# Gate logits from residual rows and centred weights, with the third norm's factor in the exponential

## The chip, the cores and the metric

The kernel runs on one core of one Trainium2 chip. The metric is the device time of one execution in microseconds; the number quoted for a kernel is the median of several executions. A core has five engines that run side by side, each taking its own instructions strictly in program order, and tied to each other only by semaphores: TensorE (PE, matrix products and transposes, its weight loads shown apart as PEld), VectorE (DVE), ScalarE (ACT), GpSimd (POOL) and SyncE (SP, which here only issues DMAs). TensorE writes to PSUM, eight banks of 128 x 512 numbers; the other data lie in SBUF.

## The reference, cut to what matters

The kernel computes one decoder layer on 8 sequences of 256 tokens with 256 features: a retention block, a cross-attention block with 16 heads, and a layer of 16 experts, each after a layer norm without learned scale. The part that the change touches is the entry to the experts:

```python
def _layernorm(x, axis=-1, eps=1e-05):
    m = jnp.mean(x, axis=axis, keepdims=True)
    v = jnp.var(x, axis=axis, keepdims=True)
    return (x - m) / jnp.sqrt(v + eps)

# tokens = _layernorm(x).reshape(-1, 256), E = 16 experts, C = int(1.25 * T / E) = 160
logits = tokens @ gate_w.T
probs = jax.nn.softmax(logits, axis=-1)
expert_idx = jnp.argmax(probs, axis=-1)
mask = jax.nn.one_hot(expert_idx, E, dtype=jnp.int32)
locations = jnp.cumsum(mask, axis=0) - 1        # a token's place in its expert's queue
mask = mask * (locations < C)                   # tokens past the capacity are dropped
```

Each kept token goes through its expert (two products with a relu between them), and the result, times the probability of the chosen expert, is added to the residual row.

## The kernel before

The work is staged. First comes retention, over four pairs of sequences (`PAIRS`), where TensorE and VectorE alternate. Then comes attention with the closing of each sequence, and then the experts, one after the other, as large weight products.

Attention is written as a list of steps T (`STEPS`), twelve per sequence (batch). Every engine walks through the same T in order, and the order of the work within a step is the order of the code. A batch's scores come in its own twelve steps: TensorE makes them (`scores`), VectorE takes their maxima (`maxima`), and the three `SCORE_BANK`s let TensorE run at most three ahead. Twelve steps later the shifted scores, their exponentials on ScalarE (`exps`), the causal mask on GpSimd (`select`) and the sums with the values (`weigh`) follow. Projections of later pairs are ten pieces (`project`, `piece_at`) at fixed steps; their three-part splits go to the score operands through SyncE (the stack transfers, `region_q<-parts` and `region_k<-parts`), which the scores of the next pair wait for.

When a batch's heads are summed, its closing begins, in visits at T = 12 (b + 2) + 3 + late. The tables `PE_VISITS`, `DVE_VISITS`, `ACT_VISITS`, `POOL_VISITS` and `SP_VISITS` give `late` for each visit on each engine. In order:

- Visits 0 and `SECOND`: the head sums of 128 tokens each are transposed (L1110) and divided by the row sums on VectorE (L769, L770, `o_n`). Visit 0 of a batch waits for `slot_ok` of the batch before, since all closings share one PSUM bank (`pair`).
- Visits 1 and 2: transposes, PSUM copy, product with `wo` (L1122), residual sum into `rec` (L779), statistics (L781 to L785, which release `x3_ok`).
- `NORM`: GpSimd makes the factor 1 / sqrt(var + eps) (L444, L445, `rstd3`). SyncE sends the residual rows to the output.
- `APPLY`: VectorE waits for the factor and writes the normalised rows `x3n` (two instructions, L789), then the token numbers into `rec` (L792).
- Visit 3: TensorE transposes `x3n` (L1129), ScalarE copies the result to `x3T`.
- Visit 4: products with the gate weights (L1135), on VectorE the largest logit, its index and the one-hot row `hot` (L798 to L807), on ScalarE the exponentials with the negated maximum as bias (L577).
- Visit 5: TensorE counts the tokens ahead in each expert's queue (L1146 to L1149), waiting for `hot` and the exponentials; VectorE makes the slot numbers (L815 to L821, `slot_ok`), GpSimd scatters the rows into `slots` (L454).

During the last batch TensorE fills its waits with products whose result nobody reads (`stay_warm`, L894), so many per visit as `WARM_VISITS` says. When all rows are scattered, the expert loop loads them from `slots`, normalises them again with the stored mean and factor, and multiplies. The gate weights are transposed on TensorE before retention (L908, copied by L672).

## Time and profile before

| What | us |
|---|---|
| median of 3 runs (465.75 to 467.56) | 465.91 |
| the profiled execution | 464.78 |
| its span, first to last instruction | 463.0 |
| TensorE busy | 412.9 (89%) |
| VectorE busy | 234.8 (51%) |
| GpSimd busy | 159.9 (35%) |
| ScalarE busy | 149.0 (32%) |

The span has three parts: retention and the first projections until about 104 us, attention with the closings until about 290 us, the experts from there on. Busy shares are means over these very different parts, so they say little by themselves; the table of busy time by stretch and the idle time ahead of single lines say more. An idle time is printed as [length <- what ended it]. The granted clock of TensorE is a share of 2.4 GHz; 0.50 is 1.2 GHz.

### The profile page before, as it was taken

The page shows a single profiled execution, that of the slowest core. Times are in us where ns is not written, and L with a number is a line of the kernel's source. Part 1 is how long each engine was busy: PE and PEld are TensorE (multiplying, and loading weights), DVE is VectorE, ACT ScalarE, POOL GpSimd, SP SyncE. Part 2 cuts the span into 40 slices and gives each one's busy share as a digit, 9 for nine tenths or more (in the row PEclk, how much of TensorE's full clock was granted, in tenths as well). Part 3 has the DMA queues.
Part 4 walks back from the last instruction along what each step waited for, and adds up shares of the span by engine and source line. Part 5 has one row for each costly group of instructions (what it writes and reads, how often), then busy time and mean ns, then how long its engine had stood idle before and what let it go on. Part 6 is the DMA issues. An engine that isn't in the chain of part 4 may idle for free.

```text
span 463.0 us, 8780 instructions
## 1 busy us (share of the span) xinstructions
PE 412.9 (89%) x3463; PEld 348.3 (75%) x3482; DVE 234.8 (51%) x627; ACT 149.0 (32%) x309; POOL 159.9 (35%) x236
## 2 busy tenths in 40 slices
PE   6899989797997989997988887799999999899991
PEld 6798568445754776575666677799998999899990
DVE  4779566786669585979784433112111221112310
ACT  1211521253745365635465421012121221121210
POOL 3636641263447344554543521102211112111121
PEclk9999999989998899999999999899999999999997
DMA  7940164465015500470101106695766787656100
GB/s 239 325 113 1 46 177 102 177 168 155 3 48 159 160 26 27 113 203 29 49 18 33 44 21 205 210 373 189 253 219 219 248 299 245 230 205 220 27 16 10
DMA packets 53112, 64.83 MB, mean 140 GB/s; under 512 B 5212, under 2 KB 47981, under 8 KB 53072
## 3 DMA queue, kind: packets, MB, share of 16 engines
q1 hardware_dynamic: 50080, 60.09, 41.5%
q0 software_dynamic: 2304, 3.85, 2.6%
q8 instruction: 28, 0.46, 0.4%
q10 hardware_dynamic: 688, 0.33, 0.3%
q14 instruction: 12, 0.10, 0.1%
HBM read 42.87 MB, written 9.51 MB: 113 GB/s over the span
## 4 chain that ended last, share of the span: by engine, by line
PE 56%; DVE 19%; DMA 10%; issue 6%; POOL 4%; ACT 3%; SPq 2%; DVEq 0%; POOLq 0%; ACTq 0%
PE bank L1207 11%; PE bank L1231 10%; PE bank L1011 4%; DMA region_q<-slots 4%; DMA out_dram<-region_q 3%; PE bank L1122 3%; PE bank L1097 3%; PE bank L1017 2%; PE bank L933 2%; DVE mx L751 2%; PE bank L943 2%; PE bank L1110 2%; PE bank L1076 2%; DVE x3n L789 2%; PE bank L1042 2%
## 5 line engine op out<-in xcount | busy, mean ns | idle before, releaser
L485 POOL DMA_INDIRECT out_dram<-region_q x32 | 29.1, 910 | 137.4 <-DVE region_q L871 132.5
L439 POOL TENSOR_SCALAR_AFFINE_SELECT pT<-pT 128x256 f32<-128x256 f32 (+1 forms) x96 | 47.8, 511 | 54.2 <-ACT pT L558 53.4
L862 DVE TENSOR_SCALAR region_q<-region_q 80x256 f32<-80x256 f32 x32 | 11.7, 406 | 105.5 <-DMA region_q<-slots 104.1
L558 ACT ACTIVATE pT<-bank 128x512 f32<-128x512 f32 x96 | 55.4, 598 | 24.5 <-PE bank L1076 15.5
L504 ACT ACTIVATE region_q<-bank 128x320 f32<-128x320 f32 (+1 forms) x40 | 18.8, 469 | 104.3 <-PE bank L1231 63.6
L751 DVE TENSOR_REDUCE mx<-bank 128x2 f32<-128x512 f32 x64 | 42.6, 681 | 2.7 <-PE bank L1042 2.6
L1231 PE MATMUL bank<-region_q,region_k 128*128 128x160 f32 x256 | 36.4, 300 | 0.0
L1207 PE MATMUL bank<-region_q,region_k 128*128 128x160 f32 x256 | 36.1, 299 | 0.0
L1207 PEld LDWEIGHTS bank<-region_q,region_k 128*128 128x128 f32 x256 | 35.2, 190 | 0.0
L1231 PEld LDWEIGHTS bank<-region_q,region_k 128*128 128x128 f32 x256 | 35.0, 190 | 0.0
L605 ACT ACTIVATE region_q<-bank 128x480 f32<-128x480 f32 (+1 forms) x32 | 16.1, 504 | 55.9 <-PE bank L1207 55.9
L894 PE MATMUL bank<-ones_b 128*128 128x128 bf16 x400 | 29.3, 231 | 1.4 <-POOL seen L368 1.4
L894 PEld LDWEIGHTS bank<-ones_b 128*128 128x128 bf16 x400 | 26.2, 105 | 2.9 <-POOL seen L368 1.4
L504 ACT ACTIVATE oT<-bank 128x256 f32<-128x256 f32 (+1 forms) x40 | 16.9, 424 | 33.1 <-PE bank L1097 28.2
L1097 PE MATMUL bank<-pT,region_v 128*32 128x128 f32 (+1 forms) x512 | 27.4, 332 | 0.0
L747 DVE TENSOR_REDUCE mx<-bank 128x4 f32<-128x512 f32 x32 | 21.7, 679 | 6.6 <-PE bank L1033 6.4
L1042 PE MATMUL bank<-region_k,region_q 96*128 96x256 bf16 x128 | 25.0, 277 | 0.0
L1076 PE MATMUL bank<-region_q,region_k 98*128 98x256 bf16 x128 | 25.0, 276 | 0.0
L430 POOL TENSOR_TENSOR qk<-qk,parts 128x512 f32<-128x512 f32 x16 | 20.0, 1248 | 8.8 <-ACT parts L550 8.8
L454 POOL DMA_INDIRECT slots<-rec,slot_u x16 | 16.5, 1031 | 17.8 <-DVE slot_u L821 13.3
L1097 PEld LDWEIGHTS bank<-pT,region_v 128*32 128x32 f32 x512 | 13.4, 109 | 12.0 <-issue 4.2
L1207 PE MATMUL bank<-region_q,region_w 128*128 128x160 f32 x128 | 19.8, 317 | 0.5 <-ACT region_q L504 0.5
(156 smaller groups left out, 845.1 us busy)
## 6 DMA issues: line engine op xcount, KB each, us to landing
region_k<-in_L_ffn_w_dram SPq DMA_DIRECT2D x16, 1024.0 KB, 7.5
region_w<-in_L_ffn_w_dram SPq DMA_DIRECT2D x8, 1024.0 KB, 7.7
region_v<-in_L_ffn_w_dram SPq DMA_DIRECT2D x8, 1024.0 KB, 6.6
region_q<-parts SPq DMA_DIRECT2D x48, 128.0 KB, 2.5
region_k<-parts SPq DMA_DIRECT2D x48, 128.0 KB, 2.4
slots<-blank SPq DMA_DIRECT2D x1, 2600.0 KB, 16.1
region_q<-slots SPq DMA_DIRECT2D x16, 162.5 KB, 2.5
xs<-in_x_dram SPq DMA_DIRECT2D x4, 512.0 KB, 5.6
```

Source lines behind the costliest of these rows:

```text
L439: pool.affine_select(out=view, in_=view, compare_op=ALU.is_ge, fill=0.0, base=0, pattern=[[0, heads], [1, P]], channel_multiplier=-1).then ...
L485: pool.indirect_dma_start(out=out_rows, out_offset=bass.IndirectOffsetOnAxis(ap=xd[:, e % 3, j, D + 3:REC].bitcast(U32), axis=0), in_=yo[: ...
L504: return act.activation(dst, src, ACT.Copy)
L558: act.activation(pT[:, n % 6, :], bank[2 + n % 2], ACT.Exp, scale=1.0 / D ** 0.5).then_inc(exp_ok, 1)
L747: dve.tensor_reduce(mx[:, b % 2, 0, U * u:U * u + U], SCORE_BANK[n % 3].rearrange("p (h k) -> p h k", h=U), AX, ALU.max).then_inc(s_max, 1)
L751: dve.tensor_reduce(mx[:, b % 2, 1, h:h + 2], SCORE_BANK[n % 3].rearrange("p (h k) -> p h k", h=2), AX, ALU.max).then_inc(s_max, 1)
L894: pe.matmul(bank[7][:, 0:P], ones_b[:], ones_b[:], start=True, stop=True)
L1042: last = pe.matmul(dst[:, i * S:(i + 1) * S], qst[0:KS, p % 2, h, o + P:o + S], kst[0:KS, p % 2, h, o:o + S], start=False, stop=(i == 1), ...
L1076: last = pe.matmul(dst[:, i * S:(i + 1) * S], kst[:, p % 2, h, o:o + P], qst[:, p % 2, h, o:o + S], start=True, stop=True)
L1097: last = pe.matmul(dst, lhs, rhs, start=(kt_ == 0), stop=(kt_ == 1), skip_group_check=True)
L1207: last = pe.matmul(bank[1 + f // 3][:, (f % 3) * CAP:(f % 3 + 1) * CAP], w1_s[e % WR][:, k, f * P:(f + 1) * P], xdT[:, k, :], start=(k == ...
L1231: last = pe.matmul(bank[4][:, k * CAP:(k + 1) * CAP], w2_s[e % WR][:, f, k * P:(k + 1) * P], hT[:, f, :], start=(f == 0), stop=(f == FT - ...
```

## The change

A row's mean doesn't matter for a product with weights whose own mean over the features has been taken away, and a positive factor of the row doesn't change which logit is largest. So the gate products now take the residual rows as they are, with centred gate weights. The normalising `x3n` and its visit are gone. VectorE copies the unscaled logits out of PSUM; maxima and indices read this copy. The factor enters only the exponentials, as scale, and as a multiplication of their bias. The counting products no longer wait for the exponentials, but the step behind them on VectorE still does. The token numbers are written behind `hot`.

The transposes of the rows wait for `rows3_ok`, set by the residual sum; in the old order they waited for `x3n`. Visits 3, 4 and 5 stand one or two steps sooner on each engine, and the last batch has 15 in place of 35 idle products ahead of visit 3. Centring takes three VectorE instructions in the first pair's retention; the gate weights are transposed behind the first scores, and the first retention products wait for their copy, since it lies in their bank.

In the diff `act`, `dve` and `pe` are ScalarE, VectorE and TensorE; `turn_gates` holds the two transposes of L908, now of the centred weights, behind a wait for `centred_ok`.

```diff
-        x3n = sb("x3n", [P, 2, D])
+        logits = sb("logits", [P, 2, E])
...
                 if v == 4:
-                    act.wait_ge(hot_ok, b + 1)
+                    act.wait_ge(bias_ok, b + 1)
+                    act.wait_ge(rstd3, b + 1)
                     for q in range(2):
-                        act.activation(gexp[:, q, :], pair[:, q, 0:E], ACT.Exp, bias=gsm[:, 1, q:q + 1],
+                        act.activation(gexp[:, q, :], logits[:, q, :], ACT.Exp, bias=gsm[:, 1, q:q + 1],
+                                       scale=rec[:, b % 2, q, D + 1:D + 2],
                                        accum_out=gsm[:, 2, q:q + 1]).then_inc(gexp_ok, 1)
...
+            def centre_gates():
+                dve.wait_ge(wv_in, 16 * 2)
+                link(dve.bn_stats(gw_st[:], gw_s[:]))
+                link(dve.bn_aggr(gw_mv[:], gw_st[:]))
+                dve.tensor_scalar(gw_c[:], gw_s[:], gw_mv[:, 0:1], None, ALU.subtract).then_inc(centred_ok, 1)
...
                 decayed(p)
+                if p == 0:
+                    dve.wait_ge(gwT_pe, 1)
+                    dve.tensor_copy(gwT[:].rearrange("p k e -> p (k e)"), bank[2][:, 0:KD * E]).then_inc(gwT_ok, 1)
...
-                    link(dve.tensor_tensor(rec[:, r, :, 0:D], pair[:, :, 0:D], xs[:, 2 * b:2 * b + 2, :], ALU.add))
+                    dve.tensor_tensor(rec[:, r, :, 0:D], pair[:, :, 0:D], xs[:, 2 * b:2 * b + 2, :], ALU.add
+                                      ).then_inc(rows3_ok, 1)
+                    dve.wait_ge(rows3_ok, b + 1)
...
-                if v == APPLY:
-                    dve.wait_ge(rstd3, b + 1)
-                    for q in range(2):
-                        last = dve.tensor_scalar(x3n[:, q, :], rec[:, r, q, 0:D], rec[:, r, q, D:D + 1],
-                                                 rec[:, r, q, D + 1:D + 2], ALU.subtract, ALU.mult)
-                    last.then_inc(x3n_ok, 1)
-                    dve.tensor_copy(rec[:, r, :, D + 3:REC].bitcast(U32),
-                                    cst[:, C_TOK + 2 * b:C_TOK + 2 * b + 2].rearrange("p (q a) -> p q a", a=1))
                 if v == 4:
                     dve.wait_ge(e5_pe, b + 1)
+                    link(dve.tensor_copy(logits[:], pair[:, :, 0:E]))
...
-                    dve.tensor_scalar(gsm[:, 1, :], top[:, :, 0], -1.0, None, ALU.mult)
...
+                    dve.wait_ge(rstd3, b + 1)
+                    dve.scalar_tensor_tensor(out=gsm[:, 1, :], in0=top[:, :, 0], scalar=-1.0,
+                                             in1=rec[:, r, :, D + 1], op0=ALU.mult, op1=ALU.mult).then_inc(bias_ok, 1)
+                    dve.tensor_copy(rec[:, r, :, D + 3:REC].bitcast(U32),
+                                    cst[:, C_TOK + 2 * b:C_TOK + 2 * b + 2].rearrange("p (q a) -> p q a", a=1))
...
             def retain(p):
                 if p >= 1:
                     pe.wait_ge(x1_ok, TPP * p)
+                else:
+                    pe.wait_ge(gwT_ok, 1)
...
                 if v == 3:
-                    pe.wait_ge(x3n_ok, b + 1)
+                    pe.wait_ge(rows3_ok, b + 1)
                     for q in range(2):
                         for k in range(KD):
-                            last = pe.transpose(pair[:, q, k * P:(k + 1) * P], x3n[:, q, k * P:(k + 1) * P], ident)
+                            last = pe.transpose(pair[:, q, k * P:(k + 1) * P], rec[:, b % 2, q, k * P:(k + 1) * P],
+                                                ident)
...
                 if v == 5:
                     pe.wait_ge(hot_ok, b + 1)
-                    pe.wait_ge(gexp_ok, 2 * b + 2)
...
                 scores1(p)
+                if p == 0:
+                    turn_gates()
...
-NORM, APPLY, SECOND = 6, 7, 8
-PE_VISITS = {0: 4, SECOND: 5, 1: 6, 2: 8, 3: 12, 4: 13, 5: 15}
-DVE_VISITS = {0: 4, SECOND: 5, 2: 8, APPLY: 9, 4: 13, 5: 15}
-ACT_VISITS = {1: 6, 3: 11, 4: 14}
-POOL_VISITS = {NORM: 9, 5: 18}
-SP_VISITS = {3: 12}
+NORM, SECOND = 6, 7
+PE_VISITS = {0: 4, SECOND: 5, 1: 6, 2: 8, 3: 10, 4: 12, 5: 14}
+DVE_VISITS = {0: 4, SECOND: 5, 2: 8, 4: 12, 5: 14}
+ACT_VISITS = {1: 6, 3: 10, 4: 13}
+POOL_VISITS = {NORM: 9, 5: 17}
+SP_VISITS = {3: 11}
...
-WARM_VISITS = {0: 15, SECOND: 20, 1: 15, 2: 15, 3: 35, 4: 15, 5: 15}
+WARM_VISITS = {0: 15, SECOND: 20, 1: 15, 2: 15, 3: 15, 4: 15, 5: 15}
```

## Rows read from the trace of the kernel before

**Rows 1.** Stretches: length; busy (count) of PE, PEld, DVE, ACT, POOL; granted clock; DMA.
```profile
223.00:241.00 18.00, 15.25 (x174) 11.07 (x175) 14.43 (x44) 9.31 (x22) 8.37 (x16) 1.00 0.10 33
...
241.00:259.00 18.00, 15.35 (x189) 11.22 (x188) 9.84 (x34) 9.53 (x22) 8.54 (x17) 1.00 0.09 32
...
259.00:272.00 13.00, 11.49 (x151) 8.75 (x149) 5.03 (x24) 5.89 (x15) 4.93 (x10) 1.00 0.11 39
...
345.00:380.00 35.00, 34.11 (x261) 33.63 (x260) 7.80 (x19) 7.09 (x15) 5.45 (x6) 1.00 0.71 236
```

**Rows 2.** Groups by line and shape, VectorE, 104 to 297 us: busy, mean ns | idle before.
```profile
L789 DVE TENSOR_SCALAR x3n<-rec 128x256 f32<-128x256 f32 x16 | 10.1, 674 | 6.4 <-POOL rec L445 6.4
```

**Rows 3.** Groups by line and shape, TensorE, 104 to 297 us.
```profile
L1110 PE MATMUL bank<-cst,oT 128*128 128x128 f32 x64 | 10.5, 289 | 6.6 <-DVE slot_u L821 5.8 <-DVE o_n L770 0.8
...
L1129 PE MATMUL bank<-cst,x3n 128*128 128x128 f32 x32 | 5.0, 280 | 4.0 <-DVE x3n L789 4.0
...
L1146 PE MATMUL bank<-hot,before_b 128*128 128x16 bf16 x16 | 1.8, 170 | 4.1 <-ACT gexp L577 2.1 <-DVE hot L807 1.1 <-issue 0.9
```

**Rows 4.** Timeline, last closing: start, duration, engine, line, operation, [idle before <-releaser].
```profile
278.29 2.12 PE L894 MATMUL bank<-ones_b 128*128 128x128 bf16 x35
...
278.49 0.69 DVE L779 TENSOR_TENSOR rec<-bank,xs 128x512 f32<-128x512 f32 x1 [3.43 <-PE bank L1122]
...
280.69 0.47 SPq L291 DMA_DIRECT2D region_v<-in_L_ffn_w_dram  x1
...
281.40 0.74 DVE L789 TENSOR_SCALAR x3n<-rec 128x256 f32<-128x256 f32 x2 [1.15 <-POOL rec L445]
...
285.57 0.19 DVE L807 TENSOR_TENSOR hot<-cst,gsm 128x32 bf16<-128x32 f32 x1
...
286.52 0.17 PE L1146 MATMUL bank<-hot,before_b 128*128 128x16 bf16 x1 [1.07 <-DVE hot L807]
...
286.91 0.17 DVE L816 TENSOR_TENSOR ahead<-bank,hot 128x32 f32<-128x32 f32 x1
...
287.41 0.15 DVE L819 SCALAR_TENSOR_TENSOR gsm<-gsm 128x2 f32<-128x2 f32 x1
```

**Rows 5.** Timeline, closing of batch 0 and the start of the next.
```profile
134.35 1.88 DVE L789 TENSOR_SCALAR x3n<-rec 128x256 f32<-128x256 f32 x2 [0.58 <-POOL rec L445]
...
146.52 0.17 PE L1146 MATMUL bank<-hot,before_b 128*128 128x16 bf16 x1 [2.10 <-ACT gexp L577]
...
148.27 1.09 PE L1110 MATMUL bank<-cst,oT 128*128 128x128 f32 x4 [0.38 <-DVE slot_u L821]
...
150.21 3.43 PE L1017 MATMUL bank<-wv_s,cT 128*128 128x256 f32 x8
...
153.48 0.60 PE L1110 MATMUL bank<-cst,oT 128*128 128x128 f32 x4
```

**Rows 6.** Busy time by stretch, behind that closing; columns as in the first group.
```profile
147.00:153.50 6.50, 6.12 (x23) 4.55 (x21) 4.09 (x14) 2.48 (x5) 4.15 (x5) 0.51 0.55 146
```

**Rows 7.** Timeline, closing of batch 4 and the start of the next.
```profile
229.75 1.13 DVE L789 TENSOR_SCALAR x3n<-rec 128x256 f32<-128x256 f32 x2 [0.59 <-POOL rec L445]
...
237.44 0.63 PE L1110 MATMUL bank<-cst,oT 128*128 128x128 f32 x4 [1.26 <-DVE slot_u L821]
...
238.88 0.66 PE L1110 MATMUL bank<-cst,oT 128*128 128x128 f32 x4 [0.26 <-DVE o_n L770]
```

**Rows 8.** Timeline, closings of batches 5 and 6 and the starts behind them.
```profile
249.48 0.66 PE L1129 MATMUL bank<-cst,x3n 128*128 128x128 f32 x4 [1.05 <-DVE x3n L789]
...
255.60 0.63 PE L1110 MATMUL bank<-cst,oT 128*128 128x128 f32 x4 [1.00 <-DVE slot_u L821]
...
272.11 0.63 PE L1110 MATMUL bank<-cst,oT 128*128 128x128 f32 x4 [0.26 <-DVE slot_u L821]
```

**Rows 9.** Timeline, TensorE at the gate weights.
```profile
8.63 0.29 PE L908 MATMUL bank<-cst,gw_s 16*128 16x16 f32 x2 [0.41 <-DMA gw_s<-in_L_ffn_gate_w_dram]
```

**Rows 10.** Timeline, GpSimd, first scatter issue of batch 2.
```profile
200.48 1.07 POOL L454 DMA_INDIRECT slots<-rec,slot_u  x1 [0.18 <-issue]
```

**Rows 11.** The scatters into `slots` (L454), all 16: from issue to landing.
```profile
DMA to landing us min/median/max: 2.3/2.7/3.6
```

More of the change, by code:

```diff
@@ L95, in decoder_layer @@
         gw_s = sb("gw_s", [E, D])
+        gw_st = sb("gw_st", [E, 6])
+        gw_mv = sb("gw_mv", [E, 2])
+        gw_c = sb("gw_c", [E, D])
         gwT = sb("gwT", [P, KD, E])
@@ L709, in retention @@
                     stats2(p - 1)
+                if p == 0:
+                    centre_gates()
                 dve.wait_ge(v_pe, 2 * p + 2)
@@ L785, in visit @@
                     dve.bn_aggr(rec[:, r, 1, D:D + 2], st3[:, 1, :]).then_inc(x3_ok, 1)
[L786 to L793 removed]
                 if v == 4:
                     dve.wait_ge(e5_pe, b + 1)
+                    link(dve.tensor_copy(logits[:], pair[:, :, 0:E]))
                     for q in range(2):
[L798 removed]
+                        dve.max(top[:, q, :], logits[:, q, :]).then_inc(dve_c, 1)
                     chain[0] += 2
@@ L801, in visit @@
                     for q in range(2):
-                        dve.max_index(topi[:, q, :], top[:, q, :], pair[:, q, 0:E]).then_inc(dve_c, 1)
+                        dve.max_index(topi[:, q, :], top[:, q, :], logits[:, q, :]).then_inc(dve_c, 1)
                     chain[0] += 2
-                    dve.tensor_scalar(gsm[:, 1, :], top[:, :, 0], -1.0, None, ALU.mult)
                     dve.wait_ge(dve_c, chain[0])
@@ L905, in _, with turn_gates @@
                 last.then_inc(wT_pe, 1)
-            pe.wait_ge(wv_in, 16 * 2)
-            for k in range(KD):
-                last = pe.transpose(bank[2][:, k * E:(k + 1) * E], gw_s[:, k * P:(k + 1) * P], ident[0:E, 0:E])
-            last.then_inc(wT_pe, 1)
+            def turn_gates():
+                pe.wait_ge(centred_ok, 1)
+                for k in range(KD):
+                    last = pe.transpose(bank[2][:, k * E:(k + 1) * E], gw_c[:, k * P:(k + 1) * P], ident[0:E, 0:E])
+                last.then_inc(gwT_pe, 1)
             def turn_rows(p):
@@ L1160, in _ @@
                 scores1(p)
+                if p == 0:
+                    turn_gates()
                 if p == FIRST_PROJECTED:
```

7 lines of the change are left out of this document (2 added, 5 removed).

## The prediction

> **What bounds the kernel now.** I read the busy table by stretches first. From 345 us on TensorE is busy 34.11 of 35 us, so there a delay or a gain from earlier is passed on unchanged to the end. In the attention part that is not so: in 223 to 241 us TensorE is busy 15.25 of 18 us, in 241 to 259 us 15.35 of 18, in 259 to 272 us 11.49 of 13 [rows 1]. VectorE comes close behind in the first of them (14.43 of 18) and falls to 9.84 and 5.03 in the other two [rows 1]. So the second question was where TensorE's missing 15% goes, and the groups by line answer it: over 104 to 297 us it stood idle 6.6 us ahead of the transposes that open a closing (mostly for `slot_u` of the batch before), 4.0 us ahead of the transposes of `x3n`, 4.1 us ahead of the counting products [rows 3]. These 14.7 us are all in the closing steps, the part the change touches. On VectorE the same chain costs the two `x3n` instructions (10.1 us for 16, so 1.27 us a closing) and 6.4 us of standing still for GpSimd's power ahead of them [rows 2]; the engine runs in order, so score maxima queue behind that.
>
> Two places weigh more than the rest. After the last batch nothing else is left to do, and the closing is a bare chain [rows 4]. And in the first closing TensorE idles 2.10 us for the exponentials, starts at 146.52, and from 147 to 153.5 us has a granted clock of 0.51, which is the lower of its two levels (1.2 of 2.4 GHz) [rows 5, 6].
>
> **The tail (last batch).** The residual sum ends at 278.49 + 0.69 = 279.18; the second `x3n` ends at 281.40 + 0.74 = 282.14 [rows 4]. The statistics, GpSimd's factor and `x3n` lie between. Now the transposes wait for the residual rows alone, so these 2.96 us leave the path; statistics and factor run beside transposes, PSUM copy and logits. The 35 idle products that TensorE is given ahead of them last from 278.29 for 2.12 us [rows 4]; 15 take 0.91, to 279.20, so they hold nothing up; all 35 would have cost 1.2 us. Added: one VectorE copy of 128x32 out of PSUM; an instruction of that size and source takes 0.17 us [rows 4], and the next one waits for its end. I take 0.20 (between 0 and 0.4). Behind `hot` (ends 285.57 + 0.19) the exponentials came first, then the counting products (from 286.52), then VectorE's steps (the second of them at 286.91) [rows 4]; now products and exponentials run side by side, while a 128x2 multiplication by the factor, 0.15 us like its kind [rows 4], comes ahead of the exponentials. That saves the products' 0.3 less 0.15, and with the links 0.15 to 0.3; I take 0.2. Sum: -2.96 + 0.2 - 0.2, about -3.0.
>
> Against it: the scatter into `slots` would start some 3 us sooner. SyncE issues two weight loads right after the last statistics, at 280.69 [rows 4], and these don't come sooner against the residual sum, so the scatter meets their end. Landings of such scatters span 2.3 to 3.6 us [rows 11], so the meeting costs 0 to 1.3; I take 0.5 and keep **-2.5** (-1.7 to -3.0).
>
> The Trainium skill (DMA: Bandwidth & Descriptors, Queues, rings and completion order) says that each DMA engine serves the queue rows with work in turn, a packet at a time, so a scatter under a weight load is interleaved with it, not put behind it. That the slowest landing was 3.6 us agrees; by that rule the tail gives -1.7 to -3.0, and no worse.
>
> **The copy of the logits.** The maxima and indices read SBUF from now on. A 128x2 instruction out of SBUF takes 0.15 us, the 128x32 one out of PSUM 0.17 [rows 4]; the larger size alone can make that difference, so I credit nothing for the source.
>
> The Trainium skill (VectorE: DVE Perf Modes, The TRN2 errata) puts 62 cycles between the two sources, 65 ns; for the four instructions that would be an estimated 0.26 us a closing, and would pay for the copy. The two rows show no such difference, and the measurement decides.
>
> **First closing (batch 0).** VectorE stands still for 0.58 us ahead of `x3n`, which takes 1.88 here [rows 5], and has no other pause of note. Both go; copy and waiting for the logits (their products now stand behind a projection piece on TensorE) put back some 0.7; the logits' steps stand one step earlier in the list, so one score maximum of 0.68 falls behind them. `slot_u` comes about 2.4 us sooner, the opening transposes of the next batch move from 148.27 to about 145.8. TensorE's wait of 2.10 us then breaks into pieces of half a microsecond, and I expect the full clock: the value projection then takes little more than half of its 3.43 us, and VectorE's normalised heads become the last to arrive, near 148.9. The second transposes start there, not at 153.48 [rows 5, 6]: **-4.5**. With the half clock still there it would be about -2.5; if all idle time went, -5.5.
>
> **Batches 1 to 4.** VectorE paces these (14.43 us busy of 18, and maxima behind it). In batch 4 it loses 1.13 + 0.59 us to `x3n` [rows 7], in the mean of all eight 1.27 + 0.80 [rows 2]. Against that stand the copy with its wait (0.3) and a new kind of wait: VectorE now stops for the logits at that step, in program order with score maxima behind it, and TensorE's scores can run only three ahead of those. I put it at 0.3 us (batches 3, 4) to 1.1 us (batches 1, 2, where projections stand ahead of the logits). Batch 1 then gains nothing, batches 2 to 4 about 1.0 each. The wait for `slot_u` at 237.44 (1.26 us) shrinks, but the next transposes, at 238.88, wait for VectorE's two `o_n` and now for two maxima more [rows 7]: that is what is late next, and why I don't book the full 1.26 + 0.26. **-3.0** (-6 to +1).
>
> **Batches 5 and 6.** No scores are left, VectorE is half idle, and the chain's waits are TensorE's own loss: 18 - 15.35 = 2.65 us and 13 - 11.49 = 1.51 us [rows 1], of which 1.05 for `x3n` and 1.00 for `slot_u` in batch 5, 0.26 for `slot_u` in batch 6 [rows 8]. With the transposes two steps after the sum, the logits two further on, and counting that doesn't wait for exponentials, I book 2.3 and 1.4: **-3.7** (-2.5 to -4.2).
>
> **Start.** The transposes of the gate weights (0.29 us at 8.63, at a time when TensorE waits for data [rows 9]) move behind the first scores, where it is busy; their PSUM copy moves ahead of the first retention products, which now wait for it. **+0.2** (0 to +0.5). The three centring instructions, each over 16x256 or less and so shorter than the residual sum's 0.69 us [rows 4], fall where VectorE waits for values, and the copy behind them isn't asked for until retention; without that cover they would cost at most 2.1 us, once.
>
> **Queues that are passed.** On GpSimd the scatter comes one step earlier, which in batches 0 and 2 puts it ahead of the last projection remainder (it ran behind it before, at 200.48 [rows 10]). Two issues of 1.07 us hold that up by some 2.4 us with the gap between them. VectorE asks for the remainder only after the second heads and a value copy, so I book nothing; the price if it is late is up to 2.4 us at each of two boundaries. SyncE's output of the rows still stands ahead of the same stack transfers: nothing.
>
> **Sum.** -2.5 - 4.5 - 3.0 - 3.7 + 0.2 = -13.5. The profiled run took 464.78 us (span 463.0 and 1.78 around it), 1.13 below the median of 465.91. So 451.3 on its scale, and 465.91 - 13.5 = **452.4**.
>
> **Rivals.**
> - The half clock stays or comes up elsewhere. For it: gaps of half a microsecond to 1.5 us remain, and a stretch like 147 to 153.5 costs about half of 6.5, 3.2 us [rows 6]. Against: waits of 1.0 to 1.3 us left the clock at 1.00 [rows 1, 7, 8]. Then 452.4 + 3.2 + up to 2 = 455.5 to 457.5.
> - The waits only change their names: TensorE waits for `hot` and `o_n` as it did for `x3n`, VectorE for logits. Batches 0 to 4 then give 1 us in all, tail and batches 5, 6 stay: 465.9 - 1 - 6.2 + 0.2, about 459. VectorE's load speaks for it, the 1.7 us it sheds in each closing against it.
> - All closing waits go [rows 3], and the low clock with them: 14.7 less some 3 that lie in the tail, 3.2 for the clock, 2.5 to 3.0 for the tail, so 17 to 18 us: 448.
> - The change does not reach the path outside the tail: 465.9 - 2.5 = 463.4 to 465, no change within the bound.
> - Slower: VectorE, stopped for the logits, holds the maxima; three score banks fill; TensorE idles 2.1 us and falls to the low clock as in batch 0 [rows 5, 6], 5.3 us each time. It decides from where that wait is some 2 us longer than what VectorE sheds (1.7). In two further closings, with batch 0 unmended and the tail and the light batches gained: 465.9 + 10.6 - 6.2 = 470.3.
>
> **Chances.** Forecast (449.5 to 455) 0.58, low clock 0.15, changed names 0.10, all waits gone 0.08, hidden 0.05, slower 0.04. The range takes in the first four with their ends: 447 to 459.5. About 0.5%, 2.3 us, is what a measurement of this kernel can tell from no change: faster 0.91, within it 0.05, slower 0.04.
>
> **What would show it.** Right: in the last closing the transposes start within 0.1 us of the residual sum's end; no granted clock near 0.5 around the first closing; TensorE's idle time for `slot_u` below 3 us in all; batches 5 and 6 together 3 to 4 us shorter. Wrong: long waits of VectorE for the logits, a low clock at a new place, scatter landings above 4 us, or waits for the stack transfers above 2 us at the batch boundaries.

## The result and the profile after

The changed kernel takes **460.22 us** (median of 4 runs, 457.94 to 460.49). The kernel before, run beside it, takes 466.68 (4 runs, 465.75 to 467.56). The ratio is 0.985, with a 95% interval of 0.981 to 0.989: faster by 6.5 us, where 13.5 were forecast and 447.0 to 459.5 was the range. A later group of runs on one chip gave the changed kernel 461.93 (12 runs) at a ratio of 0.989 (0.985 to 0.993). The profiled execution took 460.49 us (span 458.7). Ratios, here and below, leave disturbed executions out and medians don't, so the two can differ by some tenths of a per cent.

The light batches did what was forecast. Busy time by stretch, changed kernel; columns as in [rows 1]:

```profile
147.00:153.50 6.50, 5.93 (x53) 4.19 (x52) 6.04 (x19) 2.85 (x5) 4.62 (x6) 1.00 0.72 195
161.90:168.70 6.80, 5.78 (x38) 4.56 (x43) 2.07 (x3) 2.98 (x5) 2.34 (x5) 0.51 0.12 40
213.00:216.80 3.80, 3.80 (x31) 2.48 (x28) 1.89 (x3) 2.39 (x4) 1.27 (x3) 0.55 0.15 51
223.00:241.00 18.00, 16.30 (x184) 12.17 (x183) 14.52 (x44) 10.03 (x24) 9.21 (x18) 1.00 0.09 32
241.00:259.00 18.00, 16.16 (x206) 12.09 (x206) 10.79 (x39) 10.35 (x23) 9.79 (x18) 1.00 0.10 33
```

The first line answers [rows 6]: the first closing has the full clock now. The last two show TensorE at 16.3 and 16.2 of 18 us, against 15.25 and 15.35 [rows 1]. The second and third lines are new: the granted clock falls to half at 162 and at 213 us, where the kernel before had it at 1.00 throughout (from 154 to 217 us):

```profile
154.00:217.00 63.00, 57.47 (x568) 42.26 (x577) 51.21 (x135) 34.41 (x76) 28.21 (x48) 1.00 0.32 92
```

The groups of TensorE say what stands ahead of these two places (104 to 297 us; columns as in [rows 3]):

```profile
L1129 PE MATMUL bank<-cst,oT 128*128 128x128 f32 x64 | 10.1, 280 | 3.3 <-DVE o_n L786 2.5 <-DVE slot_u L836 0.6
L1052 PE MATMUL bank<-region_k,region_q 96*128 96x128 bf16 x100 | 9.9, 222 | 9.1 <-DMA region_k<-parts 7.0 <-issue 1.7 <-DVE mrow L776 0.3
L1148 PE MATMUL bank<-cst,rec 128*128 128x128 f32 x32 | 5.8, 313 | 0.0
L1165 PE MATMUL bank<-hot,before_b 128*128 128x16 bf16 x16 | 1.9, 176 | 3.5 <-DVE hot L817 3.5
```

The closing waits fell from 14.7 us [rows 3] to 6.8 us: `slot_u` from 5.8 to 0.6, the transposes of the rows from 4.0 to nothing, the counting products from 4.1 to 3.5. But the first scores of a pair (L1052; L1033 before) wait 7.0 us for the stack transfers, in three waits (1.75, 2.96 and 2.32); before it was 3.4 us (1.35, 1.00 and 1.07):

```profile
L1033 PE MATMUL bank<-region_k,region_q 96*128 96x128 bf16 x100 | 9.7, 219 | 5.5 <-DMA region_k<-parts 3.4 <-issue 1.7 <-DVE mrow L760 0.3
```

That is 3.6 us of the eight that were gained, and the low clock comes on top. The first of the three waits belongs to the second pair and lies ahead of every scatter; the other two are called the first and the second boundary below (third and fourth pair).

The table sets it out by place. A row is the distance from the start of one residual sum (L779, now L795) to the next, so row "k to k+1" holds the closing of batch k and the start of the next pair's scores, if there is one. The runs with letters are explained below.

| us | before | changed | forecast of the difference | measured | A: scatter ahead in before | B: old steps | D: fills first | E: fills first, scatter behind | F: E, longer fill |
|---|---|---|---|---|---|---|---|---|---|
| start to first sum | 131.45 | 133.99 | +0.2 | +2.54 | 136.82 | 137.97 | 131.66 | 133.82 | 136.28 |
| 0 to 1 | 30.24 | 26.01 | -4.5 | -4.23 | 30.25 | 26.99 | 26.01 | 25.62 | 25.62 |
| 1 to 2 | 20.48 | 24.89 | 0 | **+4.41** | 20.49 | 21.07 | 23.81 | 21.13 | 20.43 |
| 2 to 3 | 26.13 | 25.21 | -1.0 | -0.92 | 26.14 | 25.14 | 25.21 | 24.89 | 24.88 |
| 3 to 4 | 18.55 | 20.99 | -1.0 | **+2.44** | 20.97 | 18.94 | 19.39 | 18.02 | 18.14 |
| 4 to 5 | 18.56 | 17.22 | -1.0 | -1.34 | 18.56 | 19.67 | 17.21 | 17.21 | 17.21 |
| 5 to 6 | 16.89 | 14.77 | -2.3 | -2.12 | 16.89 | 16.07 | 14.77 | 14.78 | 14.77 |
| 6 to 7 | 16.19 | 14.74 | -1.4 | -1.45 | 16.20 | 15.70 | 14.73 | 14.73 | 14.73 |
| last sum to end | 184.51 | 180.88 | -2.5 | -3.63 | 181.38 | 181.45 | 181.01 | 183.40 | 179.94 |

The columns "before" to "F" are single profiled executions. Five of the seven rows of the closings are right within 0.35 us. Two are wrong, by 4.4 and 3.4 us, and they are the rows that hold one of these two boundaries. Here is the first one in the timeline of the changed kernel (start, duration, engine, line, [idle before <-releaser]):

```profile
150.53 1.23 POOL L458 DMA_INDIRECT slots<-rec,slot_u  x1 [0.19 <-issue]
152.07 0.99 POOL L458 DMA_INDIRECT slots<-rec,slot_u  x1 [0.30 <-issue]
153.06 1.20 POOL L434 TENSOR_TENSOR qk<-qk,parts 128x512 f32<-128x512 f32 x1
154.29 1.19 DVE L736 CAST parts<-qk 128x512 bf16<-128x512 f32 x1 [0.86 <-POOL qk L434]
155.51 0.77 DVE L737 TENSOR_TENSOR parts<-qk,parts 128x512 bf16<-128x512 f32 x1
...
162.93 0.63 PE L1052 MATMUL bank<-region_k,region_q 96*128 96x128 bf16 x4 [2.96 <-DMA region_k<-parts]
...
212.39 0.39 PE L1052 MATMUL bank<-region_k,region_q 96*128 96x128 bf16 x4 [2.32 <-DMA region_k<-parts]
```

GpSimd issues the scatter of batch 0 at 150.53 and comes to the last projection remainder only at 153.06. VectorE waits 0.86 us for it, and its cast takes 1.19 us beside GpSimd's next instruction, where one alone takes 0.42. SyncE sends the last six transfers from 156.31 on, one every 0.6 us, and TensorE, which was ready at 159.97, gets them at 162.93. Then it runs at half clock to 168.7. The last line is the other boundary.

### The profile page after: what moved, and what is told of

It reads as the page before. It is cut to its first block, busy times and chain, and to the rows that moved or that the text cites. A ratio compares the mean times of both kernels' runs of the same rounds, so it can differ in the third digit from the quotient of the medians.

```text
span 458.7 us, 8743 instructions
## 1 busy us (share of the span) xinstructions
PE 412.0 (90%) x3443; PEld 349.6 (76%) x3462; DVE 228.4 (50%) x622; ACT 152.2 (33%) x309; POOL 159.6 (35%) x236
## 4 chain that ended last, share of the span: by engine, by line
PE 64%; DVE 14%; DMA 5%; POOL 5%; issue 5%; SPq 4%; ACT 2%; DVEq 0%; POOLq 0%; ACTq 0%
PE bank L1228 15%; PE bank L1252 14%; SPq L311 4%; PE bank L1030 3%; PE bank L1116 3%; PE bank L1141 2%; DVE mx L767 2%; PE bank L909 2%; PE bank L950 2%; PE bank L960 2%; DMA region_k<-parts 2%; PE bank L1095 2%; PE bank L1155 2%; PE bank L1240 1%; PE bank L1061 1%
## 5 line engine op out<-in xcount | busy, mean ns | idle before, releaser
L508 ACT ACTIVATE region_q<-bank 128x320 f32<-128x320 f32 (+1 forms) x40 | 18.8, 470 | 102.9 <-PE bank L1252 63.6
L909 PE MATMUL bank<-ones_b 128*128 128x128 bf16 x380 | 27.0, 227 | 1.4 <-POOL seen L372 1.4
L909 PEld LDWEIGHTS bank<-ones_b 128*128 128x128 bf16 x380 | 24.1, 103 | 2.9 <-POOL seen L372 1.4
L1052 PE MATMUL bank<-region_k,region_q 96*128 96x128 bf16 x128 | 12.7, 222 | 9.2 <-DMA region_k<-parts 7.0
```

What stands on the lines that cost most here:

```text
L508: return act.activation(dst, src, ACT.Copy)
L909: pe.matmul(bank[7][:, 0:P], ones_b[:], ones_b[:], start=True, stop=True)
```

## The experiments

Each ratio is against the kernel before, run in the same group on the same chip; the medians of the kernel before there were 469.97, 468.38, 469.42 and 471.32 us, so that medians are compared within a group, and ratios across groups.

**Scatter behind the remainder.** The change's own GpSimd visit is put back.

```diff
-POOL_VISITS = {NORM: 9, 5: 17}
+POOL_VISITS = {NORM: 9, 5: 18}
```

> The changed kernel with GpSimd's last visit put back from 17 to 18 steps behind, so that the scatter again stands behind the last projection remainder. Queue theory (the scatter ahead of the remainder makes VectorE wait 0.86 and 0.77 us, the last stack transfers are issued some 2 us later, and TensorE idles 2.96 and 2.32 us at the two batch boundaries and falls to the low clock behind each): both waits for region_k fall to about 1.1 us, no granted clock of 0.5 at 162 to 169 nor at 213 to 217 us, and the time falls by 5 to 7 us, to 453 to 455. Rival (TensorE arrives sooner than before and SyncE's twelve transfers are the limit whatever stands ahead of them): the waits stay above 2 us and the time moves by less than 1 us.

Measured: 454.26 us (6 runs, 451.49 to 458.34), ratio 0.969 (0.961 to 0.978). The time agrees with the queue theory, and so does the second boundary (a wait of 1.02 us, clock 1.00, step 3 to 4 of 18.29 us). The first boundary doesn't: it waited 2.93 us in the profiled run, with the low clock behind it and a step 1 to 2 of 25.27 us, although GpSimd was done at 151.6 and VectorE at 154.65. One transfer of SyncE's was in the way (those issued in 154.6 to 155.6 us; duration min/median/max in ns):

```profile
L311 SPq DMA_DIRECT2D region_k<-parts x1: 1800/1800/1800, 154.7 to 154.7; - x1
```

It took 1.80 us where the others take 0.60. Such long issues (1.2 to 2.0 us) come up one to three times among the stack transfers of every profile, of either kernel: one at 66 to 70 us in twelve of the fourteen, the others at changing places. So this wait needed runs that repeat it (the two pairs below).

**The changed kernel once more.** No edit.

> The changed kernel itself once more, beside the others of this group. It gives the spread of its own places from one execution to the next. Theory of the queue: the waits for region_k at the second and fourth batch are again 2.3 to 3.3 us and both steps behind them again 3 to 5 us longer than in the kernels with the scatter behind the remainder; the median is 459 to 461. If these waits were chance, one or both are near 1 us here.

Measured: 461.93 us (12 runs), ratio 0.989 (0.985 to 0.993). The waits are 2.85 and 2.42 us at the two boundaries, the steps behind them 23.66 and 21.10 us, each with the low clock: not chance. (The expected median was 459 to 461.)

**Scatter ahead in the kernel before (A).** The one number, put into the kernel before.

```diff
-POOL_VISITS = {NORM: 9, 5: 18}
+POOL_VISITS = {NORM: 9, 5: 17}
```

> The kernel before with nothing changed but GpSimd's last visit, from 18 to 17 steps behind. The prediction booked this at nothing because VectorE came late to the remainder. Theory: that cover was the slow first closing itself (TensorE at the low clock, VectorE waiting 2.82 us for it at 154.1), so at the first boundary nothing changes here (wait for region_k 1.0 to 1.2 us), while at the second one, where the clock is full, the wait rises from 1.07 to 2 to 3 us with a low clock behind it: 1 to 4 us slower in all. Rival (the remainder is never late, whatever the scatter does): the same time within 0.5 us. Rival (it is late at both): 5 to 7 us slower.

Measured: 469.40 us (12 runs), ratio 1.006 (1.001 to 1.011), so 0.5 to 5 us slower, 2.8 in the middle. The steps of the table stay at those of the kernel before to 0.02 us, all but one: step 3 to 4 goes from 18.55 to 20.97. The rows of both boundaries (first boundary, then the second):

```profile
157.82 1.19 POOL L430 TENSOR_TENSOR qk<-qk,parts 128x512 f32<-128x512 f32 x1
160.80 0.42 DVE L720 CAST parts<-qk 128x512 bf16<-128x512 f32 x1
...
167.72 0.38 PE L1030 MATMUL bank<-mask_b,ident_b 128*128 128x512 bf16 x1 [0.69 <-DMA region_k<-parts]
...
206.76 1.20 POOL L430 TENSOR_TENSOR qk<-qk,parts 128x512 f32<-128x512 f32 x1
207.99 0.61 DVE L720 CAST parts<-qk 128x512 bf16<-128x512 f32 x1 [0.48 <-POOL qk L430]
...
215.40 0.38 PE L1030 MATMUL bank<-mask_b,ident_b 128*128 128x512 bf16 x1 [1.74 <-DMA region_k<-parts]
```

The theory holds, with a second wait somewhat shorter than the 2 to 3 us expected. At the first boundary the remainder is late too (done at 159.01), but VectorE asks only at 160.80, because it stood waiting for TensorE, which runs at half clock there. The slow first closing was the cover. At the second boundary there is no such cover: VectorE waits 0.48 us, the scores wait 1.74, and the granted clock of 217 to 221 us is 0.60.

**Idle products at the start, alone and with the scatter put back.** The changed kernel's profile had TensorE idle for 4.99 us ahead of the first rows and the low clock behind that (0.56 over 11 to 18.8 us).

```diff
+            for _ in range(60):
+                pe.matmul(bank[3][:, 0:P], ones_b[:], ones_b[:], start=True, stop=True)
             for p in range(PAIRS):
                 turn_rows(p)
```

> The changed kernel with 60 products whose result nobody reads, given to TensorE ahead of the transposes of the first normalised rows (about 3.5 us of the 4.99 us in which it stands idle there). Clock theory (with the gate transposes gone from this place, the idle time is unbroken and the clock is granted at half from 11 to 18.8 us): clock 1.00 there, the fold products take 2.0 instead of 3.6 us, the first fold product starts at 16.5 to 17 instead of 18.9 us, and the time falls by 2 to 3 us. Rival (VectorE's four normalising instructions are what is late, 4.04 instead of 2.32 us for the four, and the clock adds little): clock mended, but under 1 us gained.

> Both edits at once: scatter behind the remainder, and 60 products ahead of the first rows. If the two causes are all that separated the forecast from the measured time, the gains add: 7 to 10 us, to 450.5 to 453.5, and the time stands at the forecast of 452.4 within 2 us. If something else is missing (or the gain of one is taken back at the next wait), it ends at 455 to 458.

Measured: 460.87 us (6 runs), ratio 0.985 (0.977 to 0.992), for the products alone, 454.48 us, 0.973 (0.965 to 0.981), for both. Neither came to what was expected (2 to 3 us of gain; 450.5 to 453.5 us). The clock theory of the start falls: in the first run the eight products of L939 still took 3.47 us at a partly low clock, in the second 1.99 at full clock, with the same idle products ahead, and neither gained a time that can be told. In this pair only the scatter differs, though, and it is worth 6.4 us by the medians (5.4 by the ratios). Its two waits are 2.58 and 2.14 us ahead of the remainder, 0.71 and 0.72 behind it.

**What the start depends on (C, D).** Run A above has the old order of the gate transposes, and its first rows are late as well. So the start was looked at by its instructions. GpSimd's two fills of `region_v` are moved to a place where GpSimd waits for data; C is this edit in the kernel before, D in the changed one, E with the scatter at 18 besides.

```diff
+            va_heads = va.rearrange("p a t h w -> p (a t h) w")
+            pool.memset(va_heads[:, :, DH + 1:VW], 0.0).then_inc(ones_ok, 1)
+            pool.memset(va_heads[:, :, DH:DH + 1], 1.0).then_inc(ones_ok, 1)
             norm1(0)
...
-            va_heads = va.rearrange("p a t h w -> p (a t h) w")
-            pool.memset(va_heads[:, :, DH + 1:VW], 0.0).then_inc(ones_ok, 1)
-            pool.memset(va_heads[:, :, DH:DH + 1], 1.0).then_inc(ones_ok, 1)
```

> The kernel before with GpSimd's two fills of region_v moved ahead of its first norm, where GpSimd waits for data. In the profile of before the four normalising instructions of VectorE took 2.32 us and in the five profiles since, one of them with the old order of the gate transposes, 4.0 to 4.3 us, because one of the four stood still as long as GpSimd worked (its subtraction of 1.3 and its fill of 1.7 us). Theory (the start is a matter of that overlap and not of the change): with the fill gone, the four take 2.3 to 2.6 us in this run too, the first fold product starts at 15.3 to 15.7 us, no granted clock of 0.5 before 20 us, and the time is as that of the kernel before in its quick start, some 2 to 3.5 us below its median of the same chip. Rival (the late rows have another cause): 4 us again and no gain.

> The same edit in the changed kernel, scatter still ahead of the remainder. Theory of the overlap: first fold product at 15.2 to 15.8 us as in the kernel before, so the gate transposes that moved away were worth at most 0.3 us there; 2.5 to 3.5 us below the changed kernel, 457 or less. Rival (without the gate transposes the idle time of some 3 us ahead of the first rows is enough for the low clock): rows ready at 10.8 us, but a granted clock of 0.5 behind them, first fold product at 17 to 18 us, and a gain of under 1.5 us. In either case the waits for region_k at the second and fourth batch stay at 2 to 3 us.

> Scatter behind the remainder and the fills first: both causes away, no extra products. If start and boundaries were all that separated the forecast from the measured time: 451 to 453.5. The difference to the kernel before with the fills first is then the change without its two side effects: forecast -13.5 us less the 0.2 of the start. If something else is missing, 454.5 to 457, and that difference is 8 to 10 us.

Measured: C 465.81 us (12 runs), ratio 0.995 (0.991 to 0.999); D 458.83 (6 runs), 0.982 (0.976 to 0.987); E 455.00 (6 runs), 0.973 (0.967 to 0.978). D missed its 457, and C the full clock and the first fold product (L933; L950 in the changed kernel) at 15.3 to 15.7 us. The four normalising instructions of VectorE (min/median/max in ns), in A, in the changed kernel and in E:

```profile
L636 DVE TENSOR_SCALAR region_q<-xs,mv,rstd x4: 407/410/3249, 8.4 to 9.4; 128x256 f32<-128x256 f32 x4
```

```profile
L642 DVE TENSOR_SCALAR region_q<-xs,mv,rstd x4: 408/448/2990, 8.4 to 11.9; 128x256 f32<-128x256 f32 x4
```

```profile
L642 DVE TENSOR_SCALAR region_q<-xs,mv,rstd x4: 402/410/1454, 8.5 to 10.5; 128x256 f32<-128x256 f32 x4
```

Three take 0.41 us and one stands still beside GpSimd: 3 us with the fills there, 1.4 without them. In the profile of the kernel before it was 1.35, since there the instruction got through behind GpSimd's subtraction and ahead of most of its fill (done at 10.85 us; the fill ran from 10.64 to 12.48). So the profile that the forecast rested on had the lucky start, and A, C and D show that the change has no part in it. With rows in time the first fold product starts at 16.31 us in C, 15.33 in D and 17.07 in E. The low clock still comes or stays away there, with the gate transposes (C: 0.66 over 11 to 16 us) and without them (D: 1.00), so it isn't theirs either. Nor is the start all of that row: by the first residual sum the profiles lie between 131.45 and 138.18 us, also with the fills first (131.66 to 136.28), and they roughly follow the wait ahead of the second pair's scores, 1.3 us in the quickest and 3.5 in the slowest, with the low clock behind it in seven of thirteen. No scatter runs yet at that point.

The Trainium skill (SBUF — State Buffer, Who interferes with whom) says that such an instruction of VectorE can need a port pair that it shares with GpSimd, and stands still for the whole of a GpSimd instruction that came first. These rows agree, except that two GpSimd instructions in a row, 1.31 and 1.70 us, were waited for as one.

D and E again differ in the scatter alone, by 3.8 us. First scores of the third and fourth pair in D:

```profile
160.87 0.63 PE L1052 MATMUL bank<-region_k,region_q 96*128 96x128 bf16 x4 [3.24 <-DMA region_k<-parts]
208.99 0.39 PE L1052 MATMUL bank<-region_k,region_q 96*128 96x128 bf16 x4 [2.33 <-DMA region_k<-parts]
```

and in E, where the first of the two has one long issue of SyncE's (1.52 us) ahead of it:

```profile
161.32 0.39 PE L1052 MATMUL bank<-region_k,region_q 96*128 96x128 bf16 x4 [1.92 <-DMA region_k<-parts]
206.40 0.39 PE L1052 MATMUL bank<-region_k,region_q 96*128 96x128 bf16 x4 [0.97 <-DMA region_k<-parts]
```

E missed its expected 451 to 453.5; against C it gains 10.8 us by the medians and 10.3 by the ratios, where the forecast without its start is 13.7. In its profile the last row of the table is the longest of all with the new closing, 183.40 us.

**Old steps, new arithmetic (B).** Visits 3, 4 and 5 at their old places on every engine.

```diff
-PE_VISITS = {0: 4, SECOND: 5, 1: 6, 2: 8, 3: 10, 4: 12, 5: 14}
-DVE_VISITS = {0: 4, SECOND: 5, 2: 8, 4: 12, 5: 14}
-ACT_VISITS = {1: 6, 3: 10, 4: 13}
-POOL_VISITS = {NORM: 9, 5: 17}
-SP_VISITS = {3: 11}
+PE_VISITS = {0: 4, SECOND: 5, 1: 6, 2: 8, 3: 12, 4: 13, 5: 15}
+DVE_VISITS = {0: 4, SECOND: 5, 2: 8, 4: 13, 5: 15}
+ACT_VISITS = {1: 6, 3: 11, 4: 14}
+POOL_VISITS = {NORM: 9, 5: 18}
+SP_VISITS = {3: 12}
```

> The changed kernel with the old late numbers for visits 3, 4 and 5 on every engine (12, 13, 15 on TensorE, 13 and 15 on VectorE, 18 on GpSimd): the new arithmetic alone. If the gain comes from the work and waits taken away (the two normalising instructions and the factor's wait), it is within 1 us of the changed kernel with its scatter at 18 (454 to 455). If the sooner steps carry it: TensorE waits for slot_u longer, batches 5 and 6 take 2 to 3 us more (steps of 15.5 to 17 instead of 14.8 us), the first closing keeps some of its low clock, and the time is 457 to 461.

Measured: 464.26 us (12 runs), ratio 0.994 (0.991 to 0.998), slower than either range expected. So the work and the waits that are taken away are worth only some 0.6% by themselves. The first closing is the exception: row 0 to 1 falls from 30.24 to 26.99 us, with the full clock, at the old places. The other six rows take 116.6 us together, 116.8 before and 110.2 in F. TensorE's groups (104 to 300 us) show why:

```profile
L1129 PE MATMUL bank<-cst,oT 128*128 128x128 f32 x64 | 10.4, 287 | 10.5 <-DVE slot_u L836 9.7 <-DVE o_n L786 0.8
L1165 PE MATMUL bank<-hot,before_b 128*128 128x16 bf16 x16 | 1.8, 174 | 0.9 <-DVE hot L817 0.9
```

The 4.0 us for `x3n` and most of the 4.1 for the exponentials are gone, and `slot_u` is waited for 9.7 us instead of 5.8 [rows 3]. The waits changed their names. Only the sooner steps turn them into time. Whether the old arithmetic would leave room for these steps is not shown: no run has the new places alone.

**The end: more idle products, weights later.** F is E with more idle products ahead of the first expert; G puts the weight loads of the second expert behind the loads of the slots besides.

```diff
-WARM_SLOTS = 120
+WARM_SLOTS = 170
```

```diff
-            load_w(1)
...
             for e in range(3):
                 load_x(e)
+            load_w(1)
             load_w(2)
```

> Scatter behind the remainder, fills first, and 170 in place of 120 idle products ahead of the first expert's transposes. In the six profiles with the new closing TensorE stands idle 3.7 to 4.3 us there (2.2 in the two of the old one) and is granted the low clock behind it in each, for 3 to 7 us; the sooner slots leave the idle products too short. Theory (the tail gives back in low clock part of what the closing gains): 50 products more fill 2.9 us, the idle time falls to about 1 us, the clock is 1.00 behind it, the stretch from the end of the last residual sum to the end of the kernel shrinks from 179.3 to 182.7 us to about 177, and the time falls by 2 to 4 us to 451 to 453. Rival (the low clock comes whatever TensorE does there, or costs little, since weights and rows arrive late): under 1 us.

> As the run with 170 idle products, and the two weight loads of the second expert are issued behind the loads of the slots instead of 5 us ahead of the last scatter. In the changed kernel 2.3 us lie between the end of the second scatter's issue and the first load from slots, in the kernel before 1.4 us. Theory (the scatter, now sooner, meets more of these weight loads): with them away the gap falls to 1.4 us or less, the first transposes start 0.8 to 1 us sooner against the residual sum, and the time falls by about as much if the second expert's weights still come in time. Rival (the scatter's landing does not depend on them): gap unchanged at 2.1 to 2.8 us.

Measured: F 452.51 us (6 runs), ratio 0.970 (0.964 to 0.975); G 452.32 (6 runs), 0.972 (0.967 to 0.977). The first transposes and products of the experts, in the changed kernel and in F:

```profile
293.32 0.79 PE L1219 MATMUL bank<-cst,region_q 80*128 80x80 f32 x4 [3.92 <-DVE region_q L877]
294.64 6.41 PE L1228 MATMUL bank<-region_q,region_w 128*128 128x160 f32 x32 [0.53 <-ACT region_q L508]
```

```profile
288.10 0.49 PE L1219 MATMUL bank<-cst,region_q 80*128 80x80 f32 x4 [1.66 <-DVE region_q L877]
289.12 4.61 PE L1228 MATMUL bank<-region_q,region_w 128*128 128x160 f32 x32 [0.53 <-ACT region_q L508]
```

The idle time is cut and the low clock gone, and the 32 products take 4.61 us, not 6.41. From the last residual sum to the end it is 179.94 us, where the seven profiles with 120 idle products lie between 179.96 and 183.40 (mean 181.2), and the three with 170 (F, G and the last run below) have 180.2 in the mean. So it is worth about 1 us, which the spread of the times alone would not show; the expected 2 to 4 were not reached. In G the second scatter's issue ends 1.38 us ahead of the first load from `slots` (2.31 in the changed kernel, 1.37 before), as the collision theory says, and the first transposes start 13.78 us behind the residual sum's end (14.81 and 16.48). But the end comes no sooner:

```profile
309.87 0.50 PE L1219 MATMUL bank<-cst,region_q 80*128 80x80 f32 x4 [1.97 <-DVE region_q L877]
```

The rows of the fourth expert are late now, by 1.97 us, and the next ones by 0.65. G is no better than F.

**Idle products at the boundaries.** F with 25 products ahead of the wait for the stack transfers.

```diff
                 if n % (6 * NU) == 0:
+                    if n > 0:
+                        pe.wait_ge(m_ok, b)
+                        stay_warm(25)
                     pe.wait_ge(stack_in[p], STACKED)
```

> As the run with 170 idle products, and at the start of each later pair's scores 25 idle products (some 1.5 us) ahead of the wait for the stack transfers, of which the first boundary took 1.3 to 3.5 us from one execution to the next, with the low clock behind most waits above 2 us. Theory (what a late transfer costs is mostly the low clock that follows on the idle time): the idle time at the three boundaries falls below 2 us, clock 1.00 behind each, the time falls by 1 to 2 us to 450.5 to 451.5 and spreads less. Rival (the clock is not the price, or the products only push the scores back where the transfers were in time): 452.5 to 454.

Measured: 451.53 us (6 runs, 449.72 to 453.11), ratio 0.964 (0.958 to 0.970). No transfer was late in the profiled run and the clock was 1.00 at all three boundaries, but steps 1 to 2 and 3 to 4 took 21.07 and 18.92 us, more than in F (20.43 and 18.14): where transfers are in time, the products push the scores back. Against F that is inside the spread, so inconclusive. Both are faster than the kernel before and the changed one.

## Why the prediction was wrong, step by step

**The step that failed** is "Queues that are passed". It named the scatter ahead of the last remainder and its price, up to 2.4 us at each of two boundaries, and then booked nothing, because VectorE asks for the remainder late. Two things were wrong. No row was shown for that lateness, and in the trace of before it is long only at the first boundary. There VectorE stood 2.82 us for TensorE, which ran at the half clock that the same forecast meant to remove. Kernel before, VectorE at the first boundary, then GpSimd's remainder and VectorE at the second:

```profile
154.12 0.26 DVE L769 RECIPROCAL rden<-bank 128x16 f32<-128x16 f32 x1 [2.82 <-PE bank L1110]
155.41 0.41 DVE L720 CAST parts<-qk 128x512 bf16<-128x512 f32 x1
...
198.79 1.15 POOL L430 TENSOR_TENSOR qk<-qk,parts 128x512 f32<-128x512 f32 x1
202.02 0.42 DVE L720 CAST parts<-qk 128x512 bf16<-128x512 f32 x1
```

With the low clock went the cover (A: step 1 to 2 unchanged while the clock is low; changed kernel: +4.41). At the second boundary there never was enough: the remainder ended at 199.94, VectorE asked at 202.02, and two issues of 1.07 us with a gap, 2.4 by the forecast's own figure, don't fit between.

The price was too small too where the low clock followed. Step 3 to 4 takes 17.98 to 18.57 us with the scatter behind (five profiles with the new steps), 19.39 and 19.40 with it ahead and the full clock (D, and the run with idle products alone), 20.97 to 21.10 with it ahead and the low clock (A and both profiles of the changed kernel): some 1.2 us for the late transfers and 1.6 more for the clock. Step 1 to 2 takes 22.00 us with the scatter ahead and the full clock and 23.66 to 24.89 with the low clock, against 20.13 to 21.13 behind (25.27 once, with the long issue).

Scatter behind against scatter ahead, all else equal, measured 3.8 us (D, E) and 6.4 us (the pair with idle products). These are half to four fifths of the 7.8 us by which the forecast missed. From the first residual sum to the last, four profiles with the scatter ahead take 141.9 us in the mean, five with it behind 137.1, 4.7 less; the kernel before took 147.0, and the forecast of these rows is 135.8. With the scatter put back the ratios are 0.969, 0.973 and 0.973; the forecast was 452.4 of 465.91, 0.971. The total agrees better than its terms, and that is in part luck: the tail came short (below), and the profile on which the terms were sized had the quickest start of all fourteen.

The Wrong signs at the prediction's end named this case, waits for the stack transfers above 2 us with a low clock at a new place. All four Right signs came true as well; none of them looked at the queues. The rival of a half clock that "comes up elsewhere" is what happened at 162 and 213 us, where the rows came out 4.4 and 3.4 us above the forecast, more than the 3.2 to 5.2 it was given. The changed names' 459 lies near the measured 460.2 by chance: there the first closing would have gained little, and it gained 4.2.

**First closing.** Right, mechanism included: -4.23 against -4.5, with the full clock, and VectorE's normalised heads as the last to arrive ahead of the second transposes. They start 17.36 us behind the residual sum's start, 22.03 before:

```profile
151.35 0.66 PE L1129 MATMUL bank<-cst,oT 128*128 128x128 f32 x4 [0.19 <-DVE o_n L786]
```

**Batches 1 to 4.** The closings are right in sum once the scatter is behind: F against before is -0.05, -1.25, -0.41 and -1.35, together -3.1 against -3.0. **Batches 5 and 6** are right: -2.12 and -1.45 against -2.3 and -1.4. What the forecast did not see is that the gains of batches 1 to 6 hang on the steps. It credited removed instructions and waits; B shows them worth little alone there. "The waits only change their names" was the right rival for that half of the change.

**The tail.** The chain is right. In the last closing:

```profile
277.82 0.69 DVE L795 TENSOR_TENSOR rec<-bank,xs 128x512 f32<-128x512 f32 x1 [3.43 <-PE bank L1141]
...
278.56 0.66 PE L1148 MATMUL bank<-cst,rec 128*128 128x128 f32 x4
...
282.40 0.18 PE L1165 MATMUL bank<-hot,before_b 128*128 128x16 bf16 x1 [0.58 <-DVE hot L817]
...
282.45 0.40 ACT L582 ACTIVATE gexp<-logits,gsm,rec 128x16 f32<-128x16 f32 x1 [2.60 <-DVE gsm L821]
...
284.18 0.16 DVE L836 TENSOR_TENSOR slot_u<-gsm 128x2 uint32<-128x2 f32 x1
285.13 1.07 POOL L458 DMA_INDIRECT slots<-rec,slot_u  x1 [4.44 <-DVE slot_u L836]
286.51 0.97 POOL L458 DMA_INDIRECT slots<-rec,slot_u  x1 [0.30 <-issue]
```

The transposes start 0.05 us behind the sum's end (278.51), and `slot_u` is done 5.83 us behind it instead of 8.58: -2.75, where -3.0 was booked. The meeting with the weight loads cost 0.9 us, not 0.5 (2.31 us from the second issue's end to the first load, 1.37 before; the last two scatters landed in 3.45 and 3.21 us, 2.51 and 2.28 before, and in G in 2.45 and 2.29). Over the seven profiles of the new closing with 120 idle products it cost 0.8 to 2.5 us, where the forecast stopped at 1.3. What failed is the end of the sum. The stretch from the last sum to the end fell by 3.63 in the two profiles, but the kernel before was unlucky there: A and C, with the old closing, have 181.4 and 181.5 us against its 184.51, and the seven profiles of the new closing lie between 179.96 and 183.40, 181.2 in the mean. The three old ones have 182.5 in the mean, so the tail gave about 1 us, not 2.5, and next to nothing if the longest is left out. The number of idle products ahead of the first expert stayed that of the old chain; with the rows sooner TensorE stands idle for 3.7 to 5.3 us (0.5 to 2.3 in the three old ones) in these seven profiles and drops to the low clock in each. Two of the three old ones have a low clock around there too, so this is a part of the account only. F shows 1 us coming back. And G shows that an earlier first expert is not passed on to the end: "passed on unchanged", read from one busy stretch [rows 1], holds only as far as the loads of the next rows keep up.

**The start.** +2.54 against +0.2, but not the change's: the same lateness is in A, where the start is untouched. The forecast's 131.45 was the quickest of fourteen profiles.

**The copy of the logits.** Right to credit nothing for the source: the pair of maxima takes 0.25 us out of SBUF, as it did out of PSUM, and the 128x32 copy 0.19 us. The Trainium skill (VectorE: DVE Perf Modes, The TRN2 errata) would have put 65 ns between the two; no row here shows it.

What stays open: why single issues of SyncE's take 1.2 to 2.0 us, and why a low clock follows a wait of a given length in one execution and not in the next. The remaining 1.4 to 4 us of the miss are in these, in the start and in the tail, and the runs don't split them further.

## What to carry to other kernels

A cover read from the trace of before ("that engine asks late anyway") must be looked at once more under the forecast itself: if the forecast removes what makes the engine late, the cover goes with it, and the named price has to be booked. Taking a link out of a chain with fixed issue places earned little here in batches 1 to 6 until the places moved, and each place that moves takes all that the step issues past other work, on every queue. Before differences are taken apart, look in a second profile of the same kernel for the terms that change from one execution to the next; here the start (3.5 us) and the stretch behind the last sum (3 us) were as large as the terms of the sum.

## What the hardware showed

- A VectorE instruction of 0.41 us took 1.35 to 1.46 us beside one GpSimd instruction and 2.99 to 3.30 us beside two in a row (eight profiles have the fills at the old place, in seven of them it is long).
- An exponential of 128x16 with its scale from a column took 0.39 us (16 of them, mean 392 ns), without it and out of PSUM 0.27 (269 ns); 0.25 us a closing that was not in the sum.
- Of TensorE's nineteen waits of 1.7 to 3.5 us for the stack transfers, over all profiles, fourteen were followed or overlapped by the low clock (0.5 to 0.8 over the next 4 to 7 us), and five were not: 1.74 us in A was, 2.58 us with idle products at the start was not. None of the waits of 0.7 to 1.6 us was.
- A stack transfer of 128 KB takes SyncE 0.60 us to issue; one to three of the 96 in a profile take 1.2 to 2.0 us.
- The last two scatters landed in 2.45 and 2.29 us with the two weight loads moved behind them (G), and in 3.45 and 3.21 us with the two just ahead (changed kernel).
